# A four-layer graph network: the nodes' own loops taken out of the edge list, and their terms added apart

## What was changed

The set-up packs each edge's source, its end node within the block, and a mark into one integer; a loop is found as the place where the end node differs from that of the next edge, is set to zero, and the edges behind it move down by shifts of 1, 2, 4, ... 64 within a row of 128, VectorE for the packed integers and GpSimd for the edge weights. A block's boundary then falls on a step of its own, and a pass has 830 steps (832 in the first layer). The set-up is put in another order: the table of the first layer is stored ahead of the steps' rows, and A is cleared at its beginning. In the first layer a loop adds nothing. In the second, `merge_gaps`, `merge_parts`, `merge_shares` and `scale_own` add the loops' terms for all 49 blocks behind the pass. In the third ScalarE starts A with each node's own row times its own weight, and in the fourth A already holds the node's own row, so `add_sum` adds onto A there.

```diff
-S_REAL = ET + NB - 1
-ITERS = -(-S_REAL // RING)
-S = ITERS * RING
-assert S - S_REAL <= 1
+S_REAL = E // P
+LT = -(-(E - N) // P)
...
+MERGES = ((0, NB),)
...
+            def move_weights():
+                pool.wait_ge(sem("w_in"), 16 * 3)
+                pool.wait_ge(sem("words_made"), 1)
+                now = w_rows[:, :, P:2 * P]
+                pool.tensor_tensor(now, now, keep_rows, ALU.mult).then_inc(sem("w_kept"), 1)
+                for i, low in enumerate(LOW):
+                    shift = 1 << i
+                    pool.wait_ge(sem("movers"), i + 1)
+                    pool.wait_ge(sem("w_kept"), 2 * i + 1)
+                    now, to = w_rows[:, :, low:], w_rows[:, :, low - shift:2 * P - shift]
+                    pool.tensor_copy(moved_w[i], movers[i]).then_inc(sem("w_taken"), 1)
+                    pool.wait_ge(sem("w_taken"), 2 * i + 1)
+                    pool.tensor_tensor(moved_w[i], now, moved_w[i], ALU.mult).then_inc(sem("w_taken"), 1)
+                    pool.wait_ge(sem("w_taken"), 2 * i + 2)
+                    pool.tensor_tensor(now, now, moved_w[i], ALU.subtract).then_inc(sem("w_kept"), 1)
+                    pool.wait_ge(sem("w_kept"), 2 * i + 2)
+                    pool.tensor_tensor(to, to, moved_w[i], ALU.add).then_inc(sem("w_kept"), 1)
+            move_weights()
...
             def gathers_layer0():
-                for s in range(S):
+                for s in range(S0):
...
             def gathers(q):
                 pool.wait_ge(sem("x_kept"), 16 * OUTER * (q + 1))
-                for s in range(S):
+                for s in range(S_REAL):
                     if s % BATCH == 0:
-                        pool.wait_ge(sem("used"), (q + 1) * S + s + BATCH)
+                        pool.wait_ge(sem("used"), base(q) + s + BATCH)
                     pool.indirect_dma_start(ring[:, s % SLOTS, :], None, table,
                                             bass.IndirectOffsetOnAxis(src_tab[:, s:s + 1], 0)
                                             ).then_inc(sem(f"batch_in{s // BATCH % (SLOTS // BATCH)}"), 16)
-            pool.wait_ge(sem("steps_out"), 16 * (2 * EC + 2))
-            pool.memset(A[:, :, :], 0.0).then_inc(sem("sums_zero"), 1)
+            def scale_own(lo, hi):
+                pool.wait_ge(sem("shares"), len(MERGES))
+                for b in range(lo, hi):
+                    pool.tensor_scalar(H[:, b, 0:D], H[:, b, 0:D], col("be")[:, b:b + 1], None, ALU.mult).then_inc(sem("own_scaled_late"), 1)
+            pool.wait_ge(sem("src_kept"), 1)
             pool.wait_ge(sem("table_stored"), 16 * OUTER)
             gathers_layer0()
             for q in range(3):
                 pool.wait_ge(sem("table_stored"), 16 * OUTER * (q + 2))
                 gathers(q)
+                if q == 0:
+                    scale_own(*MERGES[-1])
...
+            def merge_parts(m):
+                lo, hi = MERGES[m]
+                act.wait_ge(sem("gaps"), m + 1)
+                func(col("kk")[:, lo:hi], col("kk")[:, lo:hi], ACT.Exp)
+                func(col("be")[:, lo:hi], col("be")[:, lo:hi], ACT.Exp).then_inc(sem("gap_exps"), 1)
...
+                    asked(21)
+                    chain(func(col("be"), col("xy"), ACT.Exp))
+                    for b in range(NB):
+                        func(A[:, b, :], H[:, b, :], ACT.Identity, scale=col("be")[:, b:b + 1]).then_inc(sem("own_rows"), 1)
                 group_coefs(q, 0, 0)
...
             weighted(0)
-            for b in range(S - ET - UN - SUM_LAG, NB):
-                square_sum(b)
+            for m, (lo, hi) in enumerate(MERGES[:-1]):
+                for b in range(max(lo, lo + S_REAL - LT - hi - 8), hi):
+                    scale_own(m, b)
+            merge_parts(len(MERGES) - 1)
...
-            for c in range(EC):
-                ins = dve.memset(parts_of["tile"][0][:, c, :], float(P * c))
+            dve.tensor_copy(iota_node[:, :], iota_i)
+            dve.tensor_copy(iota_b[:, :], iota_i)
+            dve.tensor_copy(iota_part[:, :], part_i)
+            dve.wait_ge(sem("edges_in"), 16 * (6 + EC))
+            ts(delta_i, dst_rows_i[:, :, 0:P], P - 1, None, ALU.bitwise_and)
+            dve.tensor_copy(last_dst, dst_rows_i[:, :, P - 1])
+            chain(tt(keep_rows, dst_rows_i[:, :, 0:P], dst_rows_i[:, :, 1:P + 1], ALU.is_equal))
+            dve.wait_ge(sem("sums_zero"), 1)
+            first = words[:, :, P:2 * P]
+            chain(stt(first, delta_i, float(1 << SRC_BITS), src_rows_i, ALU.mult, ALU.add))
+            chain(stt(first, first, float(REAL << SRC_BITS), keep_rows, ALU.add, ALU.mult))
+            dve.sem_inc(sem("words_made"), 1)
+            for i, low in enumerate(LOW):
+                shift = 1 << i
+                now, to = words[:, :, low:], words[:, :, low - shift:2 * P - shift]
+                taken = moved[:, 0:EC * (2 * P - low)].rearrange("p (c e) -> p c e", c=EC)
+                chain(ts(movers[i], now, SRC_BITS + i, 1, ALU.logical_shift_right, ALU.bitwise_and))
+                chain(tt(taken, now, movers[i], ALU.mult))
+                dve.sem_inc(sem("movers"), 1)
+                if i + 1 < len(LOW):
+                    chain(tt(now, now, taken, ALU.subtract))
+                    chain(tt(to, to, taken, ALU.add))
...
+                if q > 0:
+                    same = 1.0
+                elif same is None:
                     same = same_tab[:, bass.ds(i * SLOTS + t, 1)]
                 total = blk(A, at, 0, W)
...
+            def fade_first(i, h, at):
                 dve.wait_ge(sem("fade_t"), i * 2 + (h + 1))
-                chain(stt(fade_1, psum[:, 7, P:P + 1], -1.0, is_first[:, bass.ds(i * 2 + h, 1)], ALU.add, ALU.mult))
-                chain(ts(same_g[:, h:h + 1], fade_1, 1.0, same_tab[:, bass.ds(i * SLOTS + h * GR, 1)], ALU.add, ALU.mult))
...
+                stt(drop, psum[:, 7, P:P + 1], -1.0, first, ALU.mult, ALU.mult)
+                chain(stt(fade_1, psum[:, 7, P + 1:P + 2], -1.0, first, ALU.add, ALU.mult))
+                ts(same_g[:, h:h + 1], fade_1, 1.0, same_tab[:, bass.ds(i * SLOTS + h * GR, 1)], ALU.add, ALU.mult)
+                dve.wait_ge(sem("sum_added"), ACC_BANKS + base(0) + i * SLOTS + h * GR)
+                chain(stt(blk(A, at, AUX3, W), blk(A, at, AUX, AUX + 1), drop, blk(A, at, AUX3, W), ALU.mult, ALU.add))
+            def merge_gaps(m):
+                lo, hi = MERGES[m]
+                z, peaks = A[:, lo:hi, AUX], A[:, lo:hi, AUX3]
+                t2, t3, over, own = (col(name)[:, lo:hi] for name in ("t2", "t3", "kk", "be"))
+                ts(t3, z, 0.5, -BIG, ALU.is_lt, ALU.mult)
+                chain(ts(t2, z, 0.5, None, ALU.max))
+                chain(dve.reciprocal(t2, t2))
+                chain(tt(t2, peaks, t2, ALU.mult))
+                chain(tt(t2, t2, t3, ALU.add))
+                chain(tt(t3, H[:, lo:hi, AUX2], H[:, lo:hi, AUX3], ALU.max))
+                chain(tt(t3, t3, t2, ALU.max))
+                tt(over, t2, t3, ALU.subtract)
+                tt(own, H[:, lo:hi, AUX2], t3, ALU.subtract).then_inc(sem("gaps"), 1)
+            def merge_shares(m):
+                lo, hi = MERGES[m]
+                dve.wait_ge(sem("gap_exps"), m + 1)
+                t2, over, own = (col(name)[:, lo:hi] for name in ("t2", "kk", "be"))
+                chain(tt(t2, A[:, lo:hi, AUX], over, ALU.mult))
+                chain(tt(t2, t2, own, ALU.add))
+                chain(ts(t2, t2, 1e-10, None, ALU.add))
+                chain(dve.reciprocal(t2, t2))
+                chain(tt(over, over, t2, ALU.mult))
+                chain(tt(own, own, t2, ALU.mult))
+                ts(own, own, 1.0, None, ALU.add).then_inc(sem("shares"), 1)
             def combine(b):
-                stt(A[:, b, 0:D], A[:, b, 0:D], col("t0")[:, b:b + 1], H[:, b, 0:D], ALU.mult, ALU.add).then_inc(sem("combined"), 1)
...
+                stt(A[:, b, 0:D], A[:, b, 0:D], col("kk")[:, b:b + 1], H[:, b, 0:D], ALU.mult, ALU.add).then_inc(sem("combined"), 1)
...
             chain(ts(is_first, psum[:, 7, 2 * P:2 * P + NG], iota_part[:, 0:1], None, ALU.is_equal))
             softmax_sums()
-            dve.wait_ge(sem("sum_added"), ACC_BANKS + 2 * S)
-            totals(OUTER - 1)
-            for b in range(S - ET - UN, NB):
+            merge_gaps(len(MERGES) - 1)
+            for m, (lo, hi) in enumerate(MERGES[:-1]):
+                for b in range(max(lo, lo + S_REAL - LT - hi - 10), hi):
+                    combine(b)
+            merge_shares(len(MERGES) - 1)
+            for b in range(*MERGES[-1]):
                 combine(b)
             dve.wait_ge(sem("vectors_in"), 16 * 5)
```

More of the change, by code:

```diff
@@ L30 @@
 HALF = RING // 2
[L31 to L34 removed]
+S_REAL = E // P
+LT = -(-(E - N) // P)
+S = 840
 SH = S // 2
+assert S_REAL == LT + NB - 1 and (E - 1 - TAIL) // P < S_REAL <= S
 UN = 7
[L37 removed]
 assert NB % UN == 0 and SH <= 512 and TAIL > 96
@@ L67 @@
 LAND = 4
-assert S % GR0 == 0 and SLOTS0 * W <= NB * D and 4 * OWN <= SLOTS
-FAR = 1 << 20
```

(174 more changed lines are left out.)

375 lines of the change are left out of this document (149 added, 226 removed).

## The program it belongs to

```python
_s = randint(..., (50000,), 0, 6250); _d = randint(..., (50000,), 0, 6250); _loop = arange(6250)
src, dst = concatenate([_s, _d, _loop]), concatenate([_d, _s, _loop])
_o = argsort(dst, stable=True); src, dst = src[_o], dst[_o]
...
h = relu(layernorm(x)); x = x + L0(h)  # msg = logmap(h[src], h[dst]) * edge_weight, summed by dst: 0 for a loop
h = relu(layernorm(x)); x = x + L1(h)  # softmax over a node's edges of h[src] @ a_s + h[dst] @ a_t, weighted sum of h[src]
h = relu(layernorm(x)); x = x + L2(h)  # exp(-leaky_relu(...)) weights; weighted sum / sum of weights; elu
h = relu(layernorm(x)); x = x + L3(h)  # h @ w_self.T + b_self + (sum of h[src] / number of edges) @ w_neigh.T
```

## Baseline

| what | value |
|---|---|
| time, median of 3 runs | 5938.38 us (5931.77 to 5943.11) |
| span of the profiled execution | 5110.8 us |
| PE busy | 3290.4 us, 64% |
| DVE busy | 3431.6 us, 67% |
| ACT busy | 1841.1 us, 36% |
| POOL (GpSimd) busy | 3349.8 us, 66% |
| DMA, mean over the span | 121 GB/s, 302511 packets |
| granted TensorE clock, mean | 0.810 |

### Profiler output for the unedited kernel

How to read it: one execution, slowest core, us unless ns; L and a number is a source line. 1 busy time by engine, 2 the same in 40 slices (tenths; PEclk the granted TensorE clock), 3 DMA queues, 4 the chain that set the end, 5 groups by cost and what they waited for, 6 DMA issues and landing times. The chain is left out here.

```text
span 5110.8 us, 58785 instructions
## 1 busy us (share of the span) xinstructions
PE 3290.4 (64%) x11755; PEld 2256.4 (44%) x11755; DVE 3431.6 (67%) x10603; ACT 1841.1 (36%) x4370; POOL 3349.8 (66%) x3529
## 2 busy tenths in 40 slices
PE   2788888887444655566655666666666666666666
PEld 1556666655332333333334444444444444444444
DVE  7799999999974666666676555555558455555556
ACT  2455555555782333333344333333337100000000
POOL 1777777774007777777752777777772577777776
PEclk7899999998776777777777888888877877778787
DMA  4444444444024333333445554555554444443434
GB/s 137 136 133 132 134 133 133 133 133 120 11 91 124 107 107 107 107 107 107 107 117 153 132 132 132 132 132 134 133 133 141 138 114 114 114 114 107 113 107 142
DMA packets 302511, 617.15 MB, mean 121 GB/s; under 512 B 66649, under 2 KB 175189, under 8 KB 302166
## 3 DMA queue, kind: packets, MB, share of 16 engines
q0 software_dynamic: 168960, 467.01, 34.5%
q1 hardware_dynamic: 107862, 117.55, 7.5%
q10 hardware_dynamic: 25344, 28.85, 2.0%
HBM read 560.58 MB, written 52.57 MB: 120 GB/s over the span
## 5 line engine op out<-in xcount | busy, mean ns | idle before, releaser
L478 POOL DMA_INDIRECT X<-table,src_tab x2640 | 2500.7, 947 | 1360.5 <-issue 752.1
L585 PE MATMUL psum<-X,onehot 128*128 128x259 f32 x5280 | 1847.6, 494 | 905.8 <-ACT onehot L722 333.6
L1142 DVE SCALAR_TENSOR_TENSOR A<-A,same_tab,psum 128x259 f32 x3476 | 1671.8, 481 | 756.9 <-PE psum L585 531.8
L585 PEld LDWEIGHTS psum<-X,onehot 128*128 128x128 f32 x5280 | 1169.2, 241 | 1376.9 <-ACT onehot L722 582.4
L468 POOL DMA_INDIRECT X<-table,src_tab x880 | 836.9, 951 | 280.7 <-issue 251.6
L722 ACT ACTIVATE onehot<-G,zero_col,ecols 128x128 f32<-128x128 bf16 x1760 | 730.0, 481 | 688.9 <-PE psum L585 451.3
L594 PE MATMUL psum<-H,G 128*128 x1760 | 603.1, 429 | 249.6 <-DVE G L1238 196.3
L574 PE MATMUL psum<-X,onehot 128*128 128x259 f32 x1760 | 567.6, 407 | 4.2 <-ACT onehot L722 2.2
L594 PEld LDWEIGHTS psum<-H,G 128*128 128x128 f32 x1760 | 323.7, 205 | 429.0 <-issue 392.1
L722 ACT ACTIVATE onehot<-onehot,zero_col,coef 128x128 f32<-128x128 bf16 x880 | 365.9, 481 | 128.7 <-DVE coef L1281 103.1
L1238 DVE SCALAR_TENSOR_TENSOR G<-psum,X 128x257 f32<-128x257 f32 x880 | 367.1, 418 | 61.8 <-DMA X<-table,src_tab 38.0
(11 more groups left out here) (347 smaller groups left out, 2826.0 us busy)
## 6 DMA issues: line engine op xcount, KB each, us to landing
X<-table,src_tab POOLq DMA_INDIRECT x3520, 2.8
plain<-rows_dram SPq DMA_DIRECT2D x110, 256.0 KB
plain<-rows_dram ACTq DMA_DIRECT2D x176, 160.0 KB, 3.4
table<-H SPq DMA_DIRECT2D x21, 906.5 KB, 8.5
x_dram<-X SPq DMA_DIRECT2D x21, 896.0 KB, 4.1
X<-x_dram SPq DMA_DIRECT2D x14, 896.0 KB, 5.1
X<-in_x SPq DMA_DIRECT2D x2, 6144.0 KB
table<-A SPq DMA_DIRECT2D x7, 906.5 KB, 7.2
```

The lines of the kernel that those rows point to most:

```text
L478: pool.indirect_dma_start(ring[:, s % SLOTS, :], None, table, bass.IndirectOffsetOnAxis(src_tab[:, s:s + 1], 0)).then_inc(sem(f"batch_in{s ...
L585: pe.matmul(psum[:, k % ACC_BANKS, 0:W], hots[:, k % HOTS, :], ring[:, k, :], start=True, stop=True).then_inc(sem("used"), 1)
L1142: stt(total, total, same, psum[:, t % ACC_BANKS, 0:W], ALU.mult, ALU.add).then_inc(sem("sum_added"), 1)
```

## Expected

It took the row gathers of the four edge passes to bound the kernel: 246 + 15 - 30 - 5 = 226 us off the traced span, up to 263 in timed runs, 243 taken. Predicted 5695 us, 8 in 10 between 5650 and 5745.

## Measured

Run time went down by 3.7%.

The changed kernel takes 5717.65 us (median of 4 runs, 5706.69 to 5727.47) and the kernel before, on the same chip, 5935.08 us: 217.4 us less, a ratio of 0.9632 (95% interval 0.9615 to 0.9649).

A forecast was written before the change was run, and what follows sets the result against it.

The forecast's parts named there:

- fewer steps, all on the path: Four edge passes: 48 steps fewer in the first, 50 in each other, 198 x 1.24 us = 246 us saved.
- The price of a step: Edge passes: a step costs about 1.23 to 1.25 us, gather plus idle issue time; 1.24 us used.
- the kernel is set by GpSimd's gathers: Four edge passes: row gathers set the pace; DVE, over 90% busy in the first pass, keeps up.
- the steps carry the share: Timed runs, 16% longer than the trace: if steps carry that share, the saving is up to 263 us; 243 taken.
- the first pass to give back a part: First pass: part of its gain is given back, as DVE has little slack; no separate size given.
- The set-up: Before the first gather: gathers start 10 to 25 us earlier, 15 taken.
- GpSimd's 28 operations: Set-up, moving weights: 1 to 2 us each, hence 30 to 60 us beside DVE's similar 35 us.
- The merge behind the second pass: Between second and third pass: small operations, then 49 blocks at about 0.5 us each pipelined; adds 30 us.
- The own rows before the third pass: Before the third pass: 49 rows scaled on ScalarE, about 24 us, mostly hidden behind 40 gathered slots; 5 us remain.
- The way to a slower kernel: Set-up: GpSimd's 28 moves take 12 us each, first gather over 250 us later, ending at 5970; slower 0.03.

## Looking back

### Why the prediction was right, and where it was wrong

It forecast 5695 us, faster, by 243 us; measured were 5717.65 us, faster, by 217.4. The way and nearly the size are right, but its terms missed by more than the sum shows: the passes gave more than it said and the set-up took instead of giving. That these two cancelled, so that the total came out 26 us off, is luck.

**The main cause: fewer steps, all on the path.** The kernel is faster because its four passes have 198 steps less, one gather of 128 rows each. The prediction said that all of them lie on the path and are the gain. That held. With the steps alone put back, as empty ones at the end of each pass, the kernel took 5902.39 us instead of 5653.88, 248.5 us more and above the 5868.09 us of the kernel before: the gain is the steps' and nothing else's. Everything else that the change does costs time on the whole: 34 us net by this run, and 69 us by the traces of both kernels, 29.7 in the set-up and 38.9 behind the second pass.

**The price of a step was read from an execution that isn't typical.** The prediction took 1.24 us, GpSimd's 0.95 us a gather and 0.3 us of issue, and 246 us for all. In a second trace of the kernel before, which spans 5885.0 us, as long as its timed runs there, and not 5110.8, a step takes 1.43 to 1.50 us, and the passes of the changed kernel are shorter by 296 us from first to last gather. So the step that the kernel is set by GpSimd's gathers failed for the timed runs: most gathers there still follow each other by 1.25 us, but in the fourth pass 55 waits for free slots of the ring, with 159 us more than that, account for the slower pace. A step less saves its share of these waits as well, 1.47 us in all by the run with the empty steps. The prediction saw that the timed runs took 16% longer and named the right possibility, that the steps carry the share, but could not show it and added only 17 of the up to 37 us that it allowed. It also expected the first pass to give back a part, as VectorE has little slack in it; that pass gave 72.1 us for 48 steps, 1.50 each, and no less than the others.

**The set-up was the term that failed.** The prediction forecast that the first gather starts 15 us earlier; it starts 29.8 us later. It had counted GpSimd's 28 operations (30 to 60 us) and VectorE's 35 us as running beside each other at their own speed. They don't: a tensor-tensor operation of 896 integers on VectorE takes 1.09 us alone and 2.73 us beside GpSimd's, and VectorE's moves took 66 us and GpSimd's 75, instead of 36 and 58 where they ran one after the other. With GpSimd's moves left out the first gather started at 125.23 us and the kernel took 5627.82 us, 26.1 us less than the changed kernel; with them only put behind VectorE's moves, the operations after those were held up, and 9.8 us were won. The collision accounts for 31.4 us of the miss of 45. The rest is that the new order was worth nearly nothing: even without GpSimd's moves the first gather started only 1.7 us earlier than in the kernel before, not 15. The Trainium skill, on its page "SBUF — State Buffer", section "Who interferes with whom", says that a VectorE instruction with two inputs in SBUF contends with a GpSimd instruction that reads SBUF, that one with at most one such input does not (outside the modes that use both ports), and that the port pair which the two engines share is an exclusive lock. The traces agree: 1.09 against 2.73 us for an operation with two inputs, while one of the same size with a single input stays at 1.1 us and the batch statistics of 7 blocks at 2.38 us beside the same GpSimd work. The time added, 1.64 us, is within the length of one GpSimd operation there (1.6 to 3.6 us).

**The merge behind the second pass was nearly right in size.** This is the work that adds the loops' terms for all 49 blocks between the second and the third pass. Forecast were 30 us, measured 38.9 in that stretch. The mis-sized term is GpSimd's scaling of own rows: 0.90 us a block, 44.10 us for 49, where 0.5 us was assumed, and VectorE's and ScalarE's work waits for it block by block. That is GpSimd's own speed: the first scaling, with no VectorE operation beside it, took 0.93 us. The collision of the set-up is here too, on VectorE's side: its combining of a block, with two inputs in SBUF, took 0.69 us beside the scalings and 0.48 in the kernel before, but that ends within the 0.90 us of the next scaling. With 28 of the blocks merged from the pass's last steps on, the stretch shrank by 15.4 us and the kernel took 10.0 us less.

**The own rows before the third pass** were forecast to cost 5 us, mostly hidden behind the ring. The passes fit that: the third gave 72.4 us where the second and the fourth gave 75.6 and 76.1. No run took this term out alone.

So 50 us more than the 246 of its sum came from the passes, and 45 us were lost in the set-up and 9 in the merge. The way to a slower kernel that it named, GpSimd's 28 moves at 12 us each ahead of every gather, was far off in size: they took 1.6 to 3.6 us.

**What stays open** is why a step takes 1.43 to 1.50 us in the timed runs and not the 1.25 of the trace that spans 5110.8 us. The gathers themselves are no longer: 946 against 947 ns each on GpSimd, and 1754 against 1763 us for all their packets. In the trace of before that spans 5885.0 us, VectorE waits 331.6 us of 1,000 in the last pass, and GpSimd 79.5, for something that the profile can't place; in the one of 5110.8 us there is none of it. TensorE's granted clock is a rival: on average it is 0.752 of full speed in the slower trace and 0.810 in the faster one, with 527 and 494 ns for one of a step's matrix products. But its busy time in the fourth pass is 719 us in both, so its own work got no longer there. No run was made that tests either.

### What to carry to other kernels

Where a profile's span is far from the timed runs, trace again before a step is priced by its pace. Here the durations of gathers (947 and 946 ns) and of VectorE's sums (481 and 482 ns) held in both traces, and those of TensorE's products (494 and 527 ns) and the pace of the steps (1.25 and 1.43 to 1.50 us) did not. Before work of VectorE and GpSimd is counted as parallel, look whether VectorE's operations have two inputs in SBUF while GpSimd works there too: here GpSimd's nearly doubled VectorE's time (36 to 66 us), and shifting the work mostly shifted the collision. And work that stands behind a pass, where nothing hides it, costs nearly its full length on its slowest engine: 38.9 us for 44.1 us of GpSimd's scalings.

### What the runs showed of the hardware that was not expected

- The same kernel ran once in 5110.8 us, in the trace, and in 5924 to 5943 us in its four timed runs. Its gathers were 947 ns long in that trace and 946 in one of 5885.0 us, and their median distance was 1.251 us in both; in the longer one some 55 to 75 waits in each of the last three passes, each ahead of a batch of five gathers, make the difference.
- GpSimd's tensor-scalar operation on 256 numbers a partition took 0.90 us; VectorE's operation on 257 with a second tensor took 0.42 us. GpSimd's tensor-tensor operation on 896 to 1337 numbers took 1.8 to 3.0 us when VectorE did mostly other work, and 1.9 to 3.6 us beside VectorE's moves; its cast of 896 took 0.93 against 1.60 us. VectorE's combining operation on 256 numbers with two inputs in SBUF took 0.48 us, and 0.69 us beside GpSimd's scalings.
